# The weighted sums and the attention one turn after the gather, in the first two thirds of the turn

## The diff under test

L, H and A all work on element n - 1 in turn n, and L comes first, ahead of H. In TURN the twelve L steps stand between the first steps of T and M, H and A follow among the later steps of M, and the last third holds K with a few steps of T alone. The steps T, M, K, L, H and A themselves are as they were, as are the gather and all waits.

```diff
-TURN = """T M T M T T M M H T H T M T M H H M T M A M T A T A M A M M M T T M M L L T K K L K K K K L T L K K
-          L K L L K L K T L K T L K K T L K"""
+TURN = """T L M L T L M L T L T L M L M L T L T L L M L H T H M H M H T A M A M T A T A M A M M M T T M M T
+          K K K K K K T K K K K K T K T K K T K"""
...
-            last, this, after, next2 = ((b - 1, 1 - p, i - 1 + p), (b, p, i), (b + 1, 1 - p, i + p), (b + 2, p, i + 1))
+            last, after, next2 = (b - 1, 1 - p, i - 1 + p), (b + 1, 1 - p, i + p), (b + 2, p, i + 1)
...
-            if not isinstance(n, int) or 0 <= n < B:
-                running["L"] = sums_low(*this)
             if not isinstance(n, int) or n >= 1:
+                running["L"] = sums_low(*last)
                 running["H"] = sums_high(*last)
                 running["A"] = attend(*last)
```

More of the change, by code:

```diff
@@ L94, in __init__ @@
         self.value, self.parity = value, parity
-TURN = """T M T M T T M M H T H T M T M H H M T M A M T A T A M A M M M T T M M L L T K K L K K K K L T L K K
-          L K L L K L K T L K T L K K T L K"""
+TURN = """T L M L T L M L T L T L M L M L T L T L L M L H T H M H M H T A M A M T A T M A M M M T T M M T
+          K K K K K K T K K K K K T K T K K T K"""
 def idle(steps):
```

## The computation

```python
h = concatenate([tok(x), txt(x_txt)], axis=1)          # (64, 113, 64)
h = h + attn(layernorm(h))                             # two scans, merged
# ffn: q from x, 16 (score, index) pairs for each token and head by product keys
k = einsum('bnhk,bnhkd->bnhd', kv_scores, keys_table[ind])
v = einsum('bnhk,bnhkd->bnhd', kv_scores, values_table[ind])
attn = softmax(where(causal, einsum('bihd,bjhd->bhij', q, k), neg))
h = h + einsum('bhij,bjhd->bhid', attn, v).reshape(...) @ Wo
```

## The kernel as it stood

| what | value |
|---|---|
| median of three runs | 10076.44 us (10073.76 to 10078.46) |
| span of the profiled execution | 15864.7 us |
| TensorE matmuls, busy | 6280.3 us (40% of the span) |
| VectorE, busy | 5858.1 us (37%) |
| ScalarE, busy | 2220.1 us (14%) |
| GpSimd, busy | 7250.1 us (46%) |
| mean granted TensorE clock | 0.597 |

### Profiler output for the unedited kernel

The page is one execution under the profiler, slowest core; times in us unless marked ns, Lnnn a source line. Parts: engine busy times, 40 slices in busy tenths (PEclk is TensorE's granted clock), DMA queues, the critical chain, the costliest instruction groups (busy, mean ns, idle before and its releaser), DMA issues.

```text
span 15864.7 us, 124960 instructions
## 1 busy us (share of the span) xinstructions
PE 6280.3 (40%) x37248; PEld 5585.0 (35%) x37248; DVE 5858.1 (37%) x21130; ACT 2220.1 (14%) x4740; POOL 7250.1 (46%) x7236
## 2 busy tenths in 40 slices
PE   3343443433434434344343343443434434334342
PEld 2343332433424334233243342433423324334242
DVE  3343343433434334334343342433433334334242
ACT  1111111111111111111111111111111111111110
POOL 2535445444354453544544435445354454443544
PEclk6565665656656556566565665655656656566565
DMA  1111111111111111111111111111111111111111
GB/s 31 36 26 34 32 27 37 28 32 34 26 36 30 30 36 26 35 31 28 37 28 33 33 26 36 30 31 35 26 35 31 28 37 27 33 32 26 37 28 31
DMA packets 258040, 498.71 MB, mean 31 GB/s; under 512 B 133280, under 2 KB 141472, under 8 KB 257184
## 3 DMA queue, kind: packets, MB, share of 16 engines
q0 software_dynamic: 231424, 474.42, 11.3%
q1 hardware_dynamic: 18656, 13.92, 0.4%
q10 hardware_dynamic: 7296, 1.85, 0.1%
HBM read 487.86 MB, written 1.85 MB: 31 GB/s over the span
## 4 chain that ended last, share of the span: by engine, by line
another core or an unknown queue 30%; issue 30%; DVE 19%; PE 17%; ACT 3%; DVEq 0%; ACTq 0%; DMA 0%; SPq 0%
PE head_bank L891 5%; PE wide_bank L891 4%; PE text_bank L891 3%; PE row_bank L891 3%; DVE state L642 2%; DVE state L638 2%; DVE topi L569 1%; DVE left L556 1%; DVE topi L568 1%; PE mix_bank L891 1%; DVE found L645 1%; ACT L752 1%; DVE topv L550 1%; DVE topv L562 1%
## 5 line engine op out<-in xcount | busy, mean ns | idle before, releaser
L359 POOL DMA_INDIRECT G<-table,rows x7232 | 7249.9, 1002 | 8548.4 <-DVE spread L670 4463.8
L891 PE MATMUL head_bank<-spread,G 128*128 128x128 f32 x14464 | 2258.9, 326 | 29.4 <-issue 29.4
L891 PEld LDWEIGHTS head_bank<-spread,G 128*128 128x128 f32 x14464 | 2174.5, 240 | 55.2 <-issue 40.6
L891 PE MATMUL text_bank<-hid,wide 128*128 128x77 f32 x2048 | 455.3, 392 | 2299.1 <-ACT hid L752 2299.1
L891 PEld LDWEIGHTS text_bank<-hid,wide 128*128 128x128 f32 x2048 | 405.7, 294 | 2348.7 <-ACT hid L752 2348.7
L891 PE MATMUL mix_bank<-xbc,slim 16*128 16x113 f32 x256 | 76.3, 448 | 2780.7 <-issue 2689.4
L891 PEld LDWEIGHTS mix_bank<-xbc,slim 16*128 16x128 f32 x256 | 59.1, 318 | 2797.9 <-issue 2705.8
L891 PE MATMUL text_bank<-sq,wide 128*128 128x77 f32 x640 | 210.2, 427 | 2070.5 <-issue 1822.8
L433 DVE TENSOR_TENSOR sq<-cen,rstd 128x77 f32<-128x77 f32 x256 | 60.6, 237 | 2284.1 <-issue 2103.4
L891 PEld LDWEIGHTS text_bank<-sq,wide 128*128 128x128 f32 x640 | 147.7, 287 | 2131.3 <-issue 1915.2
L429 DVE TENSOR_TENSOR cen<-xt,text_bank 128x77 f32<-128x77 f32 x256 | 59.4, 232 | 2128.7 <-remote 1889.0
(11 more groups left out here) (173 smaller groups left out, 11015.6 us busy)
## 6 DMA issues: line engine op xcount, KB each, us to landing
G<-table,rows POOLq DMA_INDIRECT x7232
xin<-patches SPq DMA_DIRECT2D x64, 108.0 KB
wide<-wide_w SPq DMA_DIRECT2D x1, 3677.0 KB, 12.9
tok_i<-tokens SPq DMA_DIRECT2D x64, 38.5 KB
fused<-res ACTq DMA_DIRECT2D x64, 28.2 KB
slim<-slim_w SPq DMA_DIRECT2D x1, 528.5 KB, 15.0
```

Of the source, the lines that this page charges most:

```text
L359: g.indirect_dma_start(out=G[:, t, :], out_offset=None, in_=table, in_offset=bass.IndirectOffsetOnAxis(ap=rows[:, p, t:t + 1], axis=0)).th ...
L891: return t.matmul(o, lhsT, rhs, start=start, stop=stop)
```

## Expected

The prediction took the gather, close to a whole turn long, to hold up the low sums. Minus 6, minus 2, plus 4 made about 4 us a turn less, 64 times: 9,820 us, between 9,350 and 10,400.

## Timing with the edit

The edit hardly moved the run time (+0.5%).

| | before | after |
|---|---|---|
| median of the runs, us | 10076.83 (10073.76 to 10078.46) | 10124.9 (10123.44 to 10127.19) |
| ratio of after to before | | 1.005, 95% interval 1.0038 to 1.0062 |

The changed kernel is slower by 0.5%, 48 us, where 2.5% less was forecast. Its profiled execution has a span of 10122.9 us, close to its median. The profile shown ahead of the prediction is of an execution with long stalls that the timed runs do not have (15864.7 us against 10076 us).

A forecast was written before the change was run, and what follows sets the result against it.

The forecast's parts named there:

- The step that failed: Low sums at the turn's end, ahead of the row-number transposes, wait for the gather; a further turn removes 4 to 8 us a turn.
- the 175 us it was read from: First to last gather of an element: the profiled turn of about 248 us less 73 us of GpSimd waiting.
- The 2 us that the last third of a turn was to save: Last third: 27.8 us of TensorE's low sums leave, saving perhaps 2 us a turn beside a nearly full VectorE.
- The 3 to 5 us a turn that the twelve pieces of low sums were to show: First two thirds: the moved pieces mostly fill TensorE's gaps but add 3 to 5 us a turn.
- The rival that was named: Gather does not limit; half the moved 27.8 us precedes text and mixing steps, net 7 us a turn, 10,520 us; slower 0.35.

## Afterwards

### Why the prediction was wrong

The main cause: in both kernels GpSimd issues 7,232 gathers in one stream without an idle stretch once it has begun, and this stream is the time: the gathers and GpSimd's idle time before them, nearly all of it the fixed gaps, make 10,049 of 10,078 us before and 10,094 of 10,123 us after. A gather takes 0.944 us and 0.305 us stand between two, 1.25 us or 141 us a turn (one of the 64 batch elements). A gather that begins under a VectorE scan, or under a product of two tensors in SBUF, is held until that operation ends, and these holds bring the turn to 154.4 us from the first gather of one element to that of the next before, and 155.1 us after. The change leaves the number and the order of these gathers as they were. With half of them left out the time fell from 10,077 to 8,238 us in the old order and to 9,257 us in the new, and with 8 of 113 left out by 647 us in the old.

**The step that failed** is: the gather is close to a whole turn long, so the low sums (TensorE's weighted sums of the first 89 tokens) wait for it, and a further turn takes this wait away, 4 to 8 us a turn. That the gather takes close to a turn was right, though the 175 us it was read from had about 27 us of other idle stretches in them (113 us busy and 113 gaps of 0.305 us are 148 us). But I took it for a latency, which more slack hides. It is a throughput: one element needs 141 us of GpSimd before any hold, of a turn of 157 us, and the next element's gathers queue behind. The wait did go from where I saw it: TensorE waited 2036 us for gathered rows before and 669 us after, 21 us a turn less, more than forecast. None of it came out at the end, because what the sums waited for came no faster. The page before had the figures: 8 gathers in each 10 us, even in the stalled slices, are 1.25 us each, and 113 of them are 141 us of 157. What kept me from the step was the profile's own GpSimd wait of 73 us a turn, from an execution 5,788 us longer than the timed ones. The same kernel profiled again, with a span of 10,077.7 us, has no such wait. That 10,125 us lies inside the forecast's wide range of 9,350 to 10,400 us is luck, since none of the terms of its sum reached the time.

**The 2 us that the last third of a turn was to save**, little because VectorE is full there, were right in their mechanism, and the term was still too large: with half of the rows left out that stage takes 43.8 us with and without the low sums in it, and in the old order leaving out nearly all low sums as well changed 8,238 us to 8,269 us.

**The 3 to 5 us a turn that the twelve pieces of low sums were to show** in the first two thirds were mis-sized, and nearly half of the cost was not in the sum. With half of the rows left out, so that the gathers no longer set the time, the new order's turn is 16 us longer than the old one's, 143.0 us against 126.5. The low sums in their new place are 7.9 us of it: leaving out nearly all of them took the time from 9,257 to 8,750 us. Another 6 us come from the high sums (the last 24 tokens) and the attention, which now stand later, among the scans; I had not priced that they move at all. With them, and the text and mixing steps between them, back in the old order, the kernel took 8,356 us, 394 us less.

**The rival that was named**, 10,520 us because half of the moved work stands ahead of the text and mixing steps, had the right mechanism and the wrong condition. The chain did get longer, by more than its 7 us a turn, but the rival supposed that the gather does not limit the runs. The gather does, so 16 us a turn of longer chain only replaced waiting: 143 us still fit under a stream of 155 us.

**The 0.5% that was measured** comes from none of these. GpSimd's busy time rose by 45.2 us, from 7661.6 to 7706.8 us, and the span by the same 45.2 us. The gathers meet the same VectorE operations at other moments. Worked out from all gathers that begin under them: a scan holds a gather for 3.41 us after the change and 2.97 us before (mean of the 128 scans, 56 us more), since the gather begins 0.27 us into it and not 0.71 us, the first product of a rank lookup 1.49 us and 1.76 us (127 times, 34 us less), and the last product of the attention 0.37 us and nothing (62 times, 23 us more), about 45 us together. With those scans and the lookup's products issued in four pieces the holds are 306 us in either order, and the two kernels take 9,543 and 9,552 us, with overlapping intervals. So the 0.5% comes from how the gathers and VectorE's operations fall together in time, and the longer chain of the new order does not show in it. What sets that alignment was not tried.

What else stays open: why the first profiled execution of the kernel before was stalled, and the 86 us by which the kernel of 8,356 us, with half of the rows and nearly all low sums left out and those steps back in the old order, is still slower than the old kernel with the same left out (8,269 us).

### What to carry to other kernels

Compare the span of the profiled execution with the timed runs before reading any wait from it; here it was half as long again, and its waits misled, while the 0.94 us of a gather and the 1.25 us from one to the next held. For every engine, GpSimd's DMA issue too, multiply the count by the start-to-start time of its steady stretches and set it against the timed run: here that is 141 of 157 us, and no reordering of the others can gain more than the rest, 16 us a turn. Then look at what holds that engine: cutting VectorE's long operations in pieces, which gives VectorE only more instructions, gave 5.3% with four pieces and 5.8% with eight.

### What the runs showed of the hardware

A gather by GpSimd that begins during a VectorE scan (3.92 us) is held until the scan ends and finishes 0.75 to 0.77 us after it, 126 of 126 in either kernel; under the products of two SBUF tensors (1.1 and 2.3 us) held gathers finish 0.81 to 0.83 us after the product. Alone a gather takes 0.944 us. During products that read one operand from PSUM, and during VectorE reductions and reciprocals, gathers keep their 0.94 us (126 gathers that began under the 2.3 us reductions of the lookup, no hold over 0.01 us). The Trainium skill, page "SBUF — State Buffer", section "Who interferes with whom", says that a VectorE instruction with two SBUF inputs contends with a GpSimd instruction that reads SBUF, since its second input comes through the shared read interface, and that a reduction never contends on trn2. This case's traces agree on both: the gather reads its row numbers from SBUF, and the scan, with two SBUF inputs, held it for up to 3.69 us.

The first instants of an operation are an exception. The one that puts the row numbers together takes 0.34 us and has two SBUF inputs; gathers that began 0.008 to 0.020 us after its start were not held (63 of 63 in either kernel). In the new order with four pieces, gathers that met it began 0.052 to 0.065 us after its start, and all 35 were held, by 0.10 to 0.11 us. One operation with a single SBUF input held gathers too: adding 1 to the gate (0.39 us), by up to 0.22 us.

The hold is by operation: between two pieces of a scan a waiting gather gets through, so four pieces of 1.0 us took the holds from 835 to 306 us.

TensorE's granted clock in the changed kernel was 1.00, the upper level of 2.4 GHz, in the slice where the sums fill it (10.00 us busy of 10), and 0.50, the lower level of 1.2 GHz, in a slice where it has 0.71 us of work. A busy engine did not always have the upper level: around the scans TensorE was busy for 8.55 us of 10 at 0.50 (the slice from 5150 us). A matmul of the sums took 315 ns in the mean after the change and 357 ns before, and the run did not get shorter by it, since the gathers came no faster.
